# Low-rank weight merge split into high and low halves, transposes and masks moved, and convolution inputs stored position by position

### Which function is being tuned?

```python
def _L0_cond_ref(x, embedding, W0, b0, W1, b1, W2, b2, weight, bias_k):
    ...
    att = jax.nn.softmax((h @ W2 + b2) / T, axis=-1)
    agg_w = jnp.einsum('bk,koi->boi', att, weight[..., 0])
    agg_b = att @ bias_k
    out = jnp.einsum('boi,bih->boh', agg_w, x) + agg_b[:, :, None]
    return out

def _L0_ffn_ref(x, W, bias, A, Bf, coeffs, scales):
    ...
    out = jnp.einsum('bsd,od->bso', x, W) + bias
    xa = jnp.einsum('bsd,erd->ebsr', x, A)
    w = coeffs * scales
    upd = jnp.einsum('ebsr,eor,e->bso', xa, Bf, w)
    return out + upd

def _L1_cond_ref(x, c, weight, c_weight, bias):
    ...
    N, C_IN, L = (32, 32, 512)
    C_OUT, K, GROUPS = (32, 9, 4)
    C_DIM, PAD, STRIDE = (128, 4, 1)
    out = lax.conv_general_dilated(x, weight, window_strides=(STRIDE,), padding=[(PAD, PAD)], dimension_numbers=('NCH', 'OIH', 'NCH'), feature_group_count=GROUPS)
    ctx = jnp.einsum('nd,od->no', c, c_weight)
    out = out + ctx[:, :, None] + bias[None, :, None]
    return out
...
    x = x + _L0_ffn_ref(_L0_cond_ref(x, cond_128, ...), L0_ffn_W, L0_ffn_bias, L0_ffn_A, L0_ffn_Bf, L0_ffn_coeffs, L0_ffn_scales)
    x = x + _L1_ffn_ref(_L1_cond_ref(x, cond_128, L1_cond_weight, L1_cond_c_weight, fside_S_0), L1_ffn_router_w, L1_ffn_A, L1_ffn_B)
    x = x + _L2_ffn_ref(_L2_cond_ref(x, cond_128, ...), ...)
    x = x + _L3_ffn_ref(_L3_cond_ref(x, cond_128, L3_cond_weight, L3_cond_c_weight, fside_S_0), ...)
```

### What does the change do?

- The second chunk of rank 128 is split into high and low parts (`low_rank`, kept in a slot of `piece` that is free at that time) and merged with three fp32r terms instead of one fp32 product. ScalarE makes the high part of A, GpSimd its low part, VectorE both parts of Bf. Four warm-up products (`keep_warm(2)` twice) are gone; the merge of the first chunk begins between the layers of the attention instead.
- The mixing matrix is made in two halves, and `do_mix0` runs all chunks of the first half before the second.
- The low part of W0 is made by GpSimd instead of VectorE.
- The first turn of the first convolution goes ahead of the last half of `do_z0(1)`; the convolution's order and VectorE's order around it change with it (the sum of W2's chunks is interrupted by two `split_win`).
- `windows` is stored as [quarter, position, batch] instead of [batch, position]; the convolution reads 512 adjacent elements and its result lies position by position in PSUM.
- In the third pair the mask of `midT` goes ahead of the mixed bias; the last output chunk is added and released whole instead of in two halves.

```diff
         act2 = hi_lo("turned", [P, S * ROWS])
-        win = hi_lo("windows", [P, B, P + 2])
+        win = hi_lo("windows", [P, T, P + 2, NB])
         gatedT = sb("gatedT", [P, ROWS], F32R)
...
+        low_rank = {part: {"A": tiles[-1][:, 0:D], "Bf": tiles[-1][:, D:2 * D]} for part, tiles in piece_all.items()}
         w2 = {part: tiles[W2][:].rearrange("p (s f) -> p s f", s=S) for part, tiles in piece_all.items()}
...
+        def win_inner(v, q):
+            return v[:, q, 1:P + 1, :].rearrange("p m b -> p b m")
         def conv_ps(q):
-            return psum[:, 4 + q, :].rearrange("p (b m) -> p b m", b=NB)
+            return psum[:, 4 + q, :].rearrange("p (m b) -> p m b", b=NB)
...
-        def mixing_products(eng, s, layer):
+        def mixing_products(eng, s, layer, ts=slice(0, T)):
+            n = ts.stop - ts.start
             return eng.tensor_tensor(
-                prod, mixp[:, MIXP[f"wk{layer}"]].rearrange("p (o k) -> p o k", o=C).unsqueeze(1)
-                .to_broadcast([P, T, C, MK]), att[:, :, s, :].unsqueeze(2).to_broadcast([P, T, C, MK]), ALU.mult)
-        def mixing_matrix(eng, layer):
+                prod[:, ts], mixp[:, MIXP[f"wk{layer}"]].rearrange("p (o k) -> p o k", o=C).unsqueeze(1)
+                .to_broadcast([P, n, C, MK]), att[:, ts, s, :].unsqueeze(2).to_broadcast([P, n, C, MK]), ALU.mult)
+        def mixing_matrix(eng, layer, ts=slice(0, T)):
+            n = ts.stop - ts.start
             eng.tensor_tensor(
-                mix[layer][:].rearrange("p t (r o) -> p t r o", o=C),
-                agg[:].unsqueeze(2).to_broadcast([P, T, NB, C]),
-                mixp[:, MIXP["mask"]].unsqueeze(1).unsqueeze(3).to_broadcast([P, T, NB, C]), ALU.mult)\
+                mix[layer][:, ts].rearrange("p t (r o) -> p t r o", o=C),
+                agg[:, ts].unsqueeze(2).to_broadcast([P, n, NB, C]),
+                mixp[:, MIXP["mask"]].unsqueeze(1).unsqueeze(3).to_broadcast([P, n, NB, C]), ALU.mult)\
                 .then_inc(mix_ready, 1)
...
-            pool.wait_ge(mix_ready, 1)
-            pool.wait_ge(w0_lo, S)
+            pool.wait_ge(att_ready, 1)
+            pool.wait_ge(a_hi, 1)
+            nc.gpsimd.tensor_tensor(low_rank["lo"]["A"], rank_in[1], low_rank["hi"]["A"].bitcast(F32),
+                                    ALU.subtract).then_inc(a_lo, 1)
+            for q in range(S):
+                pool.wait_ge(w0_hi, q + 1)
+                nc.gpsimd.tensor_tensor(piece["lo"][W0][:, q], raw[:, W0, q], piece["hi"][W0][:, q].bitcast(F32),
+                                        ALU.subtract).then_inc(w0_lo, 1)
+            pool.wait_ge(mix_ready, HALVES)
             small_low(BANDS, *small_bands)
...
-            def merge_rank(e, chunks):
-                pe.wait_ge(bf_scaled, e + 1)
+            def merge_whole(chunks):
+                pe.wait_ge(bf_scaled, 1)
                 for q in chunks:
-                    last = product(psum[:, 4 + q, :], rank_in[e][:, tile(q)], rank_out[e], e == 0, e == ER - 1)
-                    if e == ER - 1:
+                    product(psum[:, 4 + q, :], rank_in[0][:, tile(q)], rank_out[0], True, False)
+            def merge_term(n):
+                u, v = TERMS[n]
+                pe.wait_ge(a_lo if u == "lo" else a_hi, 1)
+                pe.wait_ge(bf_lo if v == "lo" else bf_hi, 1)
+                for q in range(S):
+                    last = product(psum[:, 4 + q, :], low_rank[u]["A"][:, tile(q)], low_rank[v]["Bf"], False, n == 2)
+                    if n == 2:
                         last.then_inc(merged, 1)
...
             hidden_layer(1, lambda s: h0[:, s, :])
-            keep_warm(2)
+            pe.wait_ge(loaded["merge0"], 16)
+            merge_whole(range(1))
             do_attention()
-            keep_warm(2)
-            pe.wait_ge(loaded["merge0"], 16)
-            merge_rank(0, range(2))
+            merge_whole(range(1, 3))
             pe.wait_ge(att_ready, 1)
...
                     att_tiles[:].rearrange("p t n k -> p (t n k)")).then_inc(att_placed, 1)
-            merge_rank(0, range(2, S))
-            pe.wait_ge(loaded["merge1"], 16)
-            merge_rank(1, range(2))
+            merge_whole(range(3, S))
+            merge_term(0)
             pe.wait_ge(loaded["mix_a"], 16)
             turn_bias0()
-            merge_rank(1, range(2, S))
-            def do_mix0(s):
-                for t in range(T):
+            merge_term(1)
+            merge_term(2)
+            def do_mix0(s, h):
+                for t in range(HT * h, HT * (h + 1)):
                     last = product(psum[:, s, tile(t)], rows[:, t, tile(s)], mix[0][:, t, :], False, t == T - 1)
-                last.then_inc(mixed0, 1)
+                if h == HALVES - 1:
+                    last.then_inc(mixed0, 1)
...
                     for d in range(SHIFTS):
-                        last = product(conv_ps(q), band[i][:, layer, d, :], win[j][:, quad(q), d:d + P],
+                        last = product(conv_ps(q), band[i][:, layer, d, :], win[j][:, q, d:d + P, :],
                                        n == 0 and d == 0, n == 2 and d == SHIFTS - 1)
...
                 product(psum[:, s, :], ones_r[0:2 * T], bias_rows, True, False)
-            pe.wait_ge(mix_ready, 1)
             pe.wait_ge(loaded["xr"], 16)
-            for s in range(S):
-                do_mix0(s)
+            for h in range(HALVES):
+                pe.wait_ge(mix_ready, h + 1)
+                for s in range(S):
+                    do_mix0(s, h)
...
             for k in range(S):
+                if k == 2:
+                    do_turn(0, x1_done)
                 for n in range(3):
                     do_z0(1, k, n)
-            do_turn(0, x1_done)
             pe.wait_ge(small_split, BANDS)
             pe.wait_ge(filled, 5)
-            do_conv(0, 0, (0, 1))
+            do_conv(0, 0)
+            do_conv(0, 1, (0,))
             pe.wait_ge(ctx_kept, 1)
             do_turn(1, x1_done)
-            do_conv(0, 0, (2,))
-            do_conv(0, 1)
+            do_conv(0, 1, (1, 2))
             do_back(0, 0)
...
             nc.scalar.activation(att16[:], att16[:], ACT.Exp).then_inc(att_exp, 1)
+            act.wait_ge(loaded["merge1"], 16)
+            nc.scalar.copy(low_rank["hi"]["A"], rank_in[1]).then_inc(a_hi, 1)
...
             w0_high(0)
+            w0_high(1)
             x_high(0)
-            w0_high(1)
+            w0_high(2)
             x_high(1)
-            w0_high(2)
             x_high(2)
+            w0_high(3)
             x_high(3)
-            w0_high(3)
...
                 act.wait_ge(turned, T * layer + q + 1)
-                nc.scalar.copy(win["hi"][:, quad(q), 1:P + 1], win_ps(q)).then_inc(win_hi, 1)
+                nc.scalar.copy(win_inner(win["hi"], q), win_ps(q)).then_inc(win_hi, 1)
...
             act.dma_start(out[1], rows[:, 1]).then_inc(out_stored, 16)
-            act.wait_ge(out_done, S + 1)
+            act.wait_ge(out_done, S)
             act.dma_start(out[S - 1, :, half(1)], rows[:, S - 1, half(1)]).then_inc(out_stored, 16)
...
-            def scale_rank(e):
-                dve.wait_ge(loaded[f"merge{e}"], 16)
-                nc.vector.tensor_scalar(rank_out[e], rank_out[e], scale[:, e:e + 1], None, ALU.mult)\
+            def scale_rank():
+                dve.wait_ge(loaded["merge0"], 16)
+                nc.vector.tensor_scalar(rank_out[0], rank_out[0], scale[:, 0:1], None, ALU.mult)\
                     .then_inc(bf_scaled, 1)
+            def split_rank_out():
+                dve.wait_ge(bf_hi, 1)
+                nc.vector.scalar_tensor_tensor(out=low_rank["lo"]["Bf"], in0=rank_out[1], scalar=scale[:, 1:2],
+                                               in1=low_rank["hi"]["Bf"].bitcast(F32), op0=ALU.mult,
+                                               op1=ALU.subtract).then_inc(bf_lo, 1)
...
-            def weight_low(q):
-                dve.wait_ge(w0_hi, q + 1)
-                nc.vector.tensor_tensor(piece["lo"][W0][:, q], raw[:, W0, q], piece["hi"][W0][:, q].bitcast(F32),
-                                        ALU.subtract).then_inc(w0_lo, 1)
...
-            scale_rank(0)
+            scale_rank()
             dve.wait_ge(att_done, 1)
...
                 .then_inc(att_ready, 1)
-            scale_rank(1)
+            dve.wait_ge(loaded["merge1"], 16)
+            nc.vector.tensor_scalar(low_rank["hi"]["Bf"], rank_out[1], scale[:, 1:2], None, ALU.mult)\
+                .then_inc(bf_hi, 1)
             dve.wait_ge(att_placed, 1)
...
             mixed_biases()
-            link(mixing_products(nc.vector, 0, 0))
-            link(nc.vector.tensor_reduce(agg[:], prod, AXX, ALU.add))
-            mixing_matrix(nc.vector, 0)
-            add_low_rank(0)
-            add_low_rank(1)
+            split_rank_out()
+            for h in range(HALVES):
+                ts = slice(HT * h, HT * (h + 1))
+                link(mixing_products(nc.vector, 0, 0, ts))
```

(51 more changed lines are left out.)

### What does the profiler show before the change?

The page is one execution under the profiler, slowest core; times in us unless marked ns, Lnnn a source line. Parts: engine busy times, 40 slices in busy tenths (PEclk is TensorE's granted clock), DMA queues, the critical chain, the costliest instruction groups (busy, mean ns, idle before and its releaser), DMA issues.

```text
span 177.0 us, 2420 instructions; the slowest of 8 cores (176.2 to 177.0 us)
## 1 busy us (share of the span) xinstructions
PE 171.6 (97%) x959; PEld 146.2 (83%) x959; DVE 71.8 (41%) x150; ACT 69.4 (39%) x129; POOL 59.9 (34%) x56
## 2 busy tenths in 40 slices
PE   7999999999999998999999999999999999999992
PEld 7944999887899987988997888888888888888881
DVE  1377577984575646695417111110011110111133
ACT  3313635376453622322397206264162632022200
POOL 2000019999350280000099606519074280000000
PEclk9999999999999999999999999999999999999999
DMA  6999988052520007000005360250700000000014
GB/s 168 238 276 328 320 299 233 24 139 98 144 96 2 0 0 237 4 0 0 0 4 131 122 222 0 46 194 0 230 7 0 4 0 0 0 0 0 0 59 178
DMA packets 4106, 16.83 MB, mean 95 GB/s; under 512 B 512, under 2 KB 1280, under 8 KB 2816
## 3 DMA queue, kind: packets, MB, share of 16 engines
q1 hardware_dynamic: 3744, 16.30, 30.5%
q10 hardware_dynamic: 352, 0.40, 0.6%
HBM read 15.64 MB, written 1.05 MB: 94 GB/s over the span
## 4 chain that ended last, share of the span: by engine, by line
PE 93%; DVE 3%; ACT 2%; issue 0%; DVEq 0%; POOL 0%; ACTq 0%; POOLq 0%
PE psum L452 89%; PE psum L570 2%; DVE residual L1037 2%; PE psum L551 2%; ACT rows L892 1%; ACT windows_hi L826 0%; DVE rows L1201 0%; ACT aggb_spread L798 0%; PE psum L619 0%; ACT h L777 0%; DVE conv_with_context L1147 0%; ACT midT_split L896 0%; DVEq L118 0%; DVE conv_with_context L1144 0%; POOL ones L399 0%
## 5 line engine op out<-in xcount | busy, mean ns | idle before, releaser
L417 POOL TENSOR_TENSOR piece_lo<-piece_raw,piece_hi 128x512 fp32r<-128x512 f32 x36 | 48.1, 1369 | 58.0 <-ACT piece_hi L838 48.1
L1196 DVE TENSOR_TENSOR hidden_lo<-scratch,hidden_hi 128x512 fp32r<-128x512 f32 x16 | 12.8, 801 | 65.9 <-ACT hidden_hi L932 65.9
L927 ACT ACTIVATE scratch<-psum,later_pack 128x512 f32<-128x512 f32 x16 | 11.0, 690 | 45.0 <-PE psum L452 45.0
L452 PE MATMUL psum<-hidden_hi,piece_hi 128*128 128x512 f32 x64 | 25.0, 390 | 0.0
L452 PE MATMUL psum<-hidden_hi,piece_lo 128*128 128x512 f32 x64 | 24.9, 389 | 0.0
L452 PE MATMUL psum<-hidden_lo,piece_hi 128*128 128x512 f32 x64 | 24.9, 389 | 0.0
L452 PE MATMUL psum<-turned_hi,piece_hi 128*128 128x512 f32 (+1 forms) x104 | 23.0, 343 | 0.0
L452 PE MATMUL psum<-turned_hi,piece_lo 128*128 128x512 f32 (+1 forms) x104 | 22.8, 341 | 0.0
L452 PE MATMUL psum<-turned_lo,piece_hi 128*128 128x512 f32 (+1 forms) x104 | 22.7, 340 | 0.0
L838 ACT CAST piece_hi<-piece_raw 128x512 fp32r<-128x512 f32 x36 | 20.0, 620 | 3.0 <-DMA piece_raw<-in_pieces 3.0
L452 PEld LDWEIGHTS psum<-turned_hi,piece_lo 128*128 128x128 f32 x104 | 17.1, 189 | 2.3
(11 more groups left out here) (144 smaller groups left out, 234.1 us busy)
## 6 DMA issues: line engine op xcount, KB each, us to landing
piece_raw<-in_pieces SPq DMA_DIRECT2D x9, 1024.0 KB, 5.8
merge_pack<-in_merge SPq DMA_DIRECT2D x2, 512.0 KB, 6.5
rows<-in_xr SPq DMA_DIRECT2D x1, 1024.0 KB, 10.8
piece_raw<-in_w SPq DMA_DIRECT2D x2, 512.0 KB, 12.4
residual<-in_x SPq DMA_DIRECT2D x2, 512.0 KB, 14.7
lora_pack<-in_lora SPq DMA_DIRECT2D x1, 512.0 KB, 19.1
out<-rows SPq DMA_DIRECT2D x2, 256.0 KB, 2.1
bands<-in_bands SPq DMA_DIRECT2D x1, 384.0 KB, 15.9
```

The lines of the kernel that those rows point to most:

```text
L417: last = nc.gpsimd.tensor_tensor(part["lo"], raw[:, n % RAW_SLOTS, q], part["hi"].bitcast(F32), ALU.subtract)
L452: return nc.tensor.matmul(dst, lhsT, rhs, start=start, stop=stop)
L927: nc.scalar.activation(hidden[:, f % 2], up_ps(f), ACT.Gelu_apprx_tanh, bias=later[:, LATER["interb"]][:, f:f + 1]).then_inc(gelu, 1)
L1196: nc.vector.tensor_tensor(hid["lo"][:, slot], hidden[:, f % 2], hid["hi"][:, slot].bitcast(F32), ALU.subtract).then_inc(hid_lo, 1)
```

### How long did it take before?

| what | us |
|---|---|
| time, median of 3 runs (lowest, highest) | 178.77 (178.75, 181.79) |
| time of the profiled execution | 179.01 |
| its span on the slowest core (all cores) | 177.0 (176.2 to 177.0) |
| TensorE matmul busy | 171.6 (97%) |
| VectorE busy | 71.8 (41%) |
| ScalarE busy | 69.4 (39%) |
| GpSimd busy | 59.9 (34%) |
| share of the chain that ended last that is TensorE | 93% |
| granted TensorE clock, mean of a core | 0.997 to 1.000 |

### What happened to the run time?

The kernel now needs 0.84% more time.

| what | before | after |
|---|---|---|
| time, median of 6 runs (lowest, highest), us | 178.82 (178.69, 181.79) | 180.25 (179.57, 182.5) |
| ratio to before, 95% interval | | 1.0084 [1.0063, 1.0105] |
| profiled execution: its time, slowest core's span, us | 179.01, 177.0 | 182.5, 180.7 |
| spans of the eight cores in it, us | 176.2 to 177.0 | 176.5 to 180.7 |
| TensorE / VectorE / ScalarE / GpSimd busy, us | 171.6 / 71.8 / 69.4 / 59.9 | 172.6 / 73.7 / 73.2 / 66.3 |

The change makes the kernel 0.8% slower. Every ratio here leaves out executions over 1.5% above the fastest of the same kernel, or with one die over 1% longer than the other at a lower clock; for the changed kernel that is the profiled one, the longest of the six.

The account below looks back on a forecast made before the run. TensorE was taken as the bound, busy 97% of the span. Gains in merge, convolution, layout, third pair and end summed to 2.6 us; less 0.4 for new waits, 178.8 - 2.2 = 176.6 us, between 175.3 and 178.3.

Parts of the forecast that it names:

- the first chunk begins where the warm-up products stood, which costs the attention some tenths of latency: Merge of the first chunk, moved to the warm-up products' place: some tenths of attention latency lost, about 0.3 us net gain.
- the new layout leaves the count of columns as it is; at most 0.01 us from each of 72 products: Convolution's reading of the windows: column count unchanged, at most 0.01 us saved per product, so 0.3 us.
- The sum of 2.6 us: Whole kernel: total gain claimed for merge, convolution, layout, third pair and end, before 0.4 us is taken off.
- merge 1.3 forecast as 1.2: Merge: second chunk's fp32r products, first chunk's earlier start and the halved mixing matrix together save 1.2 us.
- first convolution 0.5 forecast as 0.3 to 0.6: Convolution: the 0.33 us wait for the first window goes and more work stands between turns, saving 0.3 to 0.6 us.
- third pair 0.75 forecast as 0.7: Third pair: TensorE's 0.7 us wait for ScalarE's copy of z, behind the mask and bias additions, goes.
- the 0.1 at the end: End of the kernel: a gain of 0.1 us.
- The split of the merge's term: Merge: 0.9 us from the second chunk (3.70 us to 2.8), about 0.3 net from the first chunk.
- The 0.4 us taken off for new waits: Whole kernel: allowance of 0.4 us for new waits, leaving a gain of 2.2 us.
- The strongest way to the other side: W0's low parts from GpSimd and second x1 both come late; time ends at 179.5 us, not faster.
- three delays named: TensorE waits 1.5 us in each half of W0 and 1 us at the second turn.

### Why was the prediction wrong?

The forecast was 176.6 us, 1.2% faster; the kernel took 180.25 us against 178.82, 0.8% slower. Two things that were taken as small decided it, and both were shown by putting them back: with only the old order of attention, warm-up and merge the ratio to before was 1.0029; with only the old layout of the windows, 1.0011; with both, 0.9932. The new order costs 0.6% with the new layout in place and 0.8% with the old one; the new layout costs 1.0% with the old order and 0.7% with the new one.

**The main cause, first half: "the first chunk begins where the warm-up products stood, which costs the attention some tenths of latency".** This step failed. It priced the wait as some tenths of a microsecond and left out what stood in that place for TensorE's clock. The changed kernel waits for the merge load between two layers of the attention, with nothing else to issue. The load lands at a different moment on each core: VectorE's scaling behind it began between 6.49 and 8.23 us on the eight cores after, and between 7.07 and 7.95 us before. The time is that of the slowest of eight cores, so one core is enough. With the old order back, the slowest core was at most 177.5 us in all eight executions that the ratio compares. In one further execution, of 183.53 us, one core still spanned 180.4 us at a mean clock of 0.981, so the old order makes the loss rare and does not rule it out.

The page "TensorE: Matmul & The Clock Gate" of the Trainium skill, section "What's actually happening", says that a clock gate halves the array's clock according to how busy it has been lately. The trace agrees: 0.50 is the lower level, and it follows the idle stretch.

**The main cause, second half: "the new layout leaves the count of columns as it is; at most 0.01 us from each of 72 products".** The reading side was about right: the window products start 0.233 us apart on average where it was 0.236, which makes 0.2 us over the 72 (0.3 forecast). What failed is that the writing side was not priced at all. The windows are now written with a step of four elements, 16 bytes. That took ScalarE's copy of 512 columns from 0.59 to 1.13 us and VectorE's from 0.68 to 1.09. The copies lie on the path between a turn and the next turn back. On a core with the full clock TensorE waited 1.37 us for the context addition behind them in the first convolution, more than the 1.19 us that the merge had gained; in the second convolution 0.5 us more went. With the old layout put back alone the copies took 0.59 and 0.69 us again and the wait of 1.37 us was gone on all eight cores.

The page "SBUF — State Buffer" of the Trainium skill, in its section on the DMA port swizzle, says that SBUF works in lines of 16 bytes and that each access that crosses to a new line pays a penalty. The trace agrees for ScalarE's writes: with a step of 16 bytes, a new line each time, its copy took 1.9 times as long. VectorE's copy, which writes and also reads `windows_hi` at that step, took 1.6 times as long; which of the two costs it was not separated. The same section gives four fp32 elements as the reach of a free step; here a step of exactly four was already dear. VectorE's addition of the context, which now reads PSUM with the same step and writes SBUF without one, stayed at 0.69 us.

**What held.** The sum of 2.6 us, less its 0.3 for the layout, can be read from the cores with the full clock and the old layout put back: core 0 ended 2.3 us earlier than before (174.4 for 176.7), the other four 1.6 to 2.0 us. By stages on core 0: merge 1.3 forecast as 1.2, first convolution 0.5 forecast as 0.3 to 0.6, third pair 0.75 forecast as 0.7; the 0.1 at the end did not come (from the down products on, 82.3 us before and 82.4 after). The split of the merge's term was off. The forecast read 3.70 us for four plain products, a busy time that overlaps the next product; by starts they take 3.5. All merge products together take 7.2 us before and 6.8 after on core 0, so the fp32r terms save 0.4 us and not 0.9, and the rest comes from the earlier start. That start is also why the clock was lost, and with the order put back W0's products still begin 0.6 us earlier than before (20.40 for 21.01). The 0.4 us taken off for new waits was too little: the wait behind the window copies alone is 1.37.

**The strongest way to the other side** was given as 179.5 us by way of late low parts of W0 and a late second residual. The time lay beyond it, by another way. GpSimd's four low parts took 5.05 us in a row on core 0, and W0's products ran without a wait. Of the three delays named, only the one at the second turn came, at 0.41 us for the 1 us feared, and by the way that was named: an addition of W2's chunks between two window copies and the second residual. With the old layout of the windows put back it stayed at 0.34 to 0.36 us on three of the five cores with the full clock; with the old order put back it was 0.15 us or less on every core. The layout was not among the ways considered, nor was the clock.

**Left open.** In one execution of the changed kernel the slowest core spanned 180.1 us at a mean clock of 1.000, and the run with warm-up products ahead of the wait had one core of 178.6 to 178.9 us in three executions. In another execution of that second kernel a core spanned 181.5 us at 0.997. None of these left a trace, and neither did the one with the old order and a core at 0.981; whether a late load alone made them was not tried. It was not tried either whether turning the batches into PSUM position by position, so that the copies write without a step, would keep the new layout's order at the old price.

### What carries over to other kernels?

A warm-up product in front of a load whose landing varies can keep the granted clock up on the core where the load is latest, and the slowest core sets the time. So before real work takes its place, read the landing on every core and ask what TensorE does if it comes 1 us later. When a layout is changed for a reader, price the writers too: look for the step in bytes of each copy's destination, and follow what stands behind the copy in its engine's order.

### What did the runs show of the hardware that was not expected?

- fp32r products with 512 adjacent moving elements and with four runs of 128 cost nearly the same: they start 0.233 and 0.236 us apart.
